# One stage for the QKV projections, the shared expert and the routing picks, per 512 tokens, with stationary weights

**Profiler page.** The page is one execution under the profiler, slowest core; times in us unless marked ns, Lnnn a source line. Parts: engine busy times, 40 slices in busy tenths (PEclk is TensorE's granted clock), DMA queues, the critical chain, the costliest instruction groups (busy, mean ns, idle before and its releaser), DMA issues.

```text
span 2762.6 us, 60818 instructions
## 1 busy us (share of the span) xinstructions
PE 2532.0 (92%) x20308; PEld 1612.5 (58%) x20309; DVE 1919.6 (69%) x2893; ACT 1547.6 (56%) x3402; POOL 887.6 (32%) x1154
## 2 busy tenths in 40 slices
PE   6877878899989999998499999999999999999998
PEld 5767868889979999987133333333333333333333
DVE  6653333334435555554699999999999999999994
ACT  3332222223323333332088888888888888888887
POOL 3222333347722222222010151442514425144250
PEclk9997998999989999999599999999999999999999
DMA  8992222234212222222633352533525335254330
GB/s 282 375 366 41 45 38 40 46 77 134 67 54 69 70 69 69 69 66 57 89 75 54 64 102 42 96 75 63 101 42 96 78 60 102 42 96 79 59 73 24
DMA packets 180247, 244.80 MB, mean 89 GB/s; under 512 B 45148, under 2 KB 124188, under 8 KB 180072
## 3 DMA queue, kind: packets, MB, share of 16 engines
q1 hardware_dynamic: 150104, 166.47, 27.7%
q0 software_dynamic: 29984, 76.12, 9.4%
HBM read 148.31 MB, written 93.79 MB: 88 GB/s over the span
## 4 chain that ended last, share of the span: by engine, by line
PE 41%; DVE 10%; issue 1%; ACT 0%; SPq 0%; DMA 0%; POOLq 0%; POOL 0%; DVEq 0%
PE p_o L1209 17%; PE p L1199 15%; DVE part L1051 9%; PE p L1186 7%; PE p L1192 1%; DMA k_op<-ali_scratch 0%; ACT probs L1160 0%; PE p L1219 0%; POOLq L964 0%; POOL q_op L963 0%; SPq L910 0%; ACT o_sb L1147 0%; SPq L897 0%; DVE fin L1034 0%; DVE fin L1033 0%
## 5 line engine op out<-in xcount | busy, mean ns | idle before, releaser
L1051 DVE TENSOR_REDUCE part<-p 128x2 f32<-128x1024 f32 x1024 | 1244.1, 1225 | 103.6 <-PE p L1186 93.3
L1160 ACT ACTIVATE probs<-p 128x512 f32<-128x512 f32 x2048 | 1112.7, 597 | 239.4 <-PE p L1199 198.7
L1186 PE MATMUL p<-k_op,q_op 50*128 50x512 f32 x2048 | 760.0, 462 | 42.6 <-DMA k_op<-ali_scratch 32.3
L1199 PE MATMUL p<-q_op,k_op 51*128 51x512 f32 x2048 | 759.5, 451 | 30.8 <-DVE part L1051 26.0
L1209 PE MATMUL p_o<-probs,v_op 128*32 128x256 f32 x8192 | 655.5, 391 | 5.5 <-ACT o_sb L1147 1.6
L1199 PEld LDWEIGHTS p<-q_op,k_op 51*128 51x128 f32 x2048 | 317.4, 185 | 456.4 <-ACT probs L1160 356.7
L711 ACT CAST ht_hi<-pe_h 128x256 fp32r<-128x256 f32 x264 | 98.5, 373 | 597.3 <-PE pe_h L647 515.3
L1209 PEld LDWEIGHTS p_o<-probs,v_op 128*32 128x32 f32 x8192 | 163.1, 108 | 337.0 <-ACT probs L1160 248.7
L1186 PEld LDWEIGHTS p<-k_op,q_op 50*128 50x128 f32 x2048 | 307.4, 188 | 57.6 <-issue 32.4
L749 DVE TENSOR_TENSOR ht_lo<-pe_h,ht_hi 128x256 fp32r<-128x256 f32 x264 | 112.2, 425 | 250.6 <-ACT ht_hi L712 205.2
L616 POOL DMA_INDIRECT xe<-xn_scratch,ids x136 | 129.0, 949 | 409.9 <-DMA ids<-lists_scratch 402.4
(11 more groups left out here) (189 smaller groups left out, 4391.5 us busy)
## 6 DMA issues: line engine op xcount, KB each, us to landing
qk_scratch<-qk_out SPq DMA_DIRECT2D x32, 1024.0 KB, 12.3
k_op<-qk_scratch SPq DMA_DIRECT2D x192, 128.0 KB
q_op<-qk_scratch SPq DMA_DIRECT2D x192, 128.0 KB
yr_scratch<-y SPq DMA_DIRECT2D x136, 128.0 KB
v_scratch<-v_out SPq DMA_DIRECT2D x16, 1024.0 KB, 17.5
v_op<-v_scratch SPq DMA_DIRECT2D x32, 512.0 KB, 9.6
x<-in_x POOLq DMA_DIRECT2D x16, 512.0 KB, 10.0
xn_scratch<-xn POOLq DMA_DIRECT2D x16, 512.0 KB, 8.7
```

Of the source, the lines that this page charges most:

```text
L1051: v.tensor_reduce(part[c_ % 2][:, kh, :, qb], p1[bank][:], AX.X, ALU.max, negate=True).then_inc(s["s1_read"], 1)
L1160: a.activation(probs[kb % 4][:, h], p2[bank2(u, r)][:], ACT.Exp).then_inc(s["s2_read"], 1)
L1186: return t.matmul(p1[bank][:, x], q_op[u][lo:lo + S1_ROWS, pair, q0:q0 + P], k_op[u][lo:lo + S1_ROWS, pair, kh * 512:(kh + 1) * 512], star ...
L1199: t.matmul(p2[bank][:], k_op[u][lo:lo + S2_ROWS, pair, kb * P:(kb + 1) * P], q_op[u][lo:lo + S2_ROWS, pair, half * HQ:(half + 1) * HQ], st ...
```

**Starting point.**

| what | value |
|---|---|
| time, median of 3 runs | 2770.62 us (2765.98 to 2773.03) |
| time of the profiled execution | 2764.21 us |
| span of its profile | 2762.6 us |
| PE busy | 2532.0 us, 92% |
| DVE busy | 1919.6 us, 69% |
| ACT busy | 1547.6 us, 56% |
| POOL busy | 887.6 us, 32% |
| DMA traffic | 244.80 MB, mean 89 GB/s |

**Computes.**

```python
# x: (8, 1024, 256) float32; T = 8192 tokens, D = 256, H = 16 heads of 16
xn = layernorm(x)
def attn(x, W_kqv):                      # ALiBi bias, softmax over 1024 keys
    k_, q_, v_ = split(x @ W_kqv.T, 3)
    score = einsum('bhsd,bhnd->bhsn', q, k) / sqrt(D) + bias
    return einsum('bhsn,bhnd->bhsd', softmax(score), v)
def ffn(x, ...):                         # E = 8 experts, K = 2, F = 352; shared expert of width 2 * 352
    scores = softmax(x @ gate_w.T)
    topk_w, topk_i = top_k(scores, 2);  topk_w = topk_w / topk_w.sum(-1) * 2.5
    y = sum over the two picked experts of topk_w * (silu(x @ w_gate[e]) * (x @ w_up[e])) @ w_down[e]
    return y + (silu(x @ sw_gate) * (x @ sw_up)) @ sw_down
out = x + attn(xn, W_kqv) + ffn(xn, ...)
```

**Modification.**

`project` and the shared expert become one stage, `front`. For each tile of 512 tokens it makes q and k, the values, and the shared expert's hidden values with the weights stationary and the 512 tokens moving, so the hidden values come out in the layout that the second product wants. It picks the experts for the tile, counts, and scatters the tile's token numbers. x and its transposed copy stay on chip, and the base (x plus the shared expert) is stored from there. All first products share a ring of four PSUM banks. The loops of this stage are unrolled. The routed experts' raw weights are loaded in the first eight tiles, and are split into high and low parts by ACT and DVE between this stage and the routed one. The table of the tiles is computed there too; the last part of it (`rows_of_y`) runs on GpSimd after the last gather.

```diff
@@ -117,33 +117,30 @@
                 return early_ctx.enter_context(nc.sbuf_tensor(name, shape, dt))
 
             keep.update(
-                staging=(sb("gu32", [P, KD, GU]), sb("dn32", [P, DN])),
-                shared_gu=[sb(f"shared_gu_{h}", [P, KD * NS * GU], F32R) for h in ("hi", "lo")],
-                shared_dn=[sb(f"shared_dn_{h}", [P, NS * DN], F32R) for h in ("hi", "lo")],
-                slot_i=sb("slot_i", [P, 2, NBLK], I32),
-                token=sb("token", [P, NBLK], I32),
+                raw_gu=sb("wgu_lo", [P, KD * E * GU], F32R),
+                raw_dn=sb("wdn_lo", [P, E * DN], F32R),
+                raw_in=kernel_ctx.enter_context(nc.semaphore("raw_in")),
             )
+            front(nc, keep, scratch, x, wqkv, gate_wt, sw_gate, sw_up, sw_down, w_gate, w_up, w_down,
...
+def front(nc, keep, scratch, x, wqkv, gate_wt, sw_gate, sw_up, sw_down, w_gate, w_up, w_down, ident_in, tri_in, ali):
     with ExitStack() as ctx:
         sb, ps, sem = stage(nc, ctx, keep)
         ident, logits, pick, slot, count, em8 = (keep[k] for k in ("ident", "logits", "pick", "slot", "count", "em8"))
-
-        w32, w_hi, w_lo = (sb(n, [P, KD, 3 * D + E], t) for n, t in (("w32", F32), ("w_hi", F32R), ("w_lo", F32R)))
+        raw_gu, raw_dn = keep["raw_gu"], keep["raw_dn"]
+        FS = NS * F
...
+        p_u = ps("p_u", [P, 4, TT])
+        p_y = ps("p_y", [P, TB, D])
+
...
+        KINDS = ["qk"] * 4 + ["v"] * 4 + ["g", "u"] * 3 + ["r"] + ["g", "u"] * 2 + ["m"]
+        READ_LAST = {"qk": "dve", "v": "act", "g": "act", "u": "dve", "r": "dve", "m": "dve"}
+        NU = len(KINDS)
+        FIRST_U = {"qk": 0, "v": 4, "r": 14}
+        G_AT, U_AT = (8, 10, 12, 15, 17, 19), (9, 11, 13, 16, 18, 19)
+
...
+            load_x(0)
             sp.dma_start(ident[:], ident_in).then_inc(s["const_in"], 16)
             sp.dma_start(tri[:], tri_in).then_inc(s["const_in"], 16)
+            load_x(1)
+            load_x(2)
             sp.dma_start(scratch["ali"], ali).then_inc(s["ali_st"], 16)
...
+            for n in range(2):
+                store_xn(n)
+            for n in range(NT):
+                for c in range(4):
+                    sp.wait_ge(*u_done("dve", n, c))
+                    sp.dma_start(scratch["qk"][:, c * P:(c + 1) * P, n * TT:(n + 1) * TT].rearrange("h p t -> p h t"),
+                                 qk_out[c][:].bitcast(F32)).then_inc(s[f"qk_st{c}"], 16)
+                if n:
+                    store_base(n - 1)
+                sp.wait_ge(*u_done("act", n, 7))
+                sp.dma_start(vr[n], v_out[:].rearrange("p b h c -> p b (h c)")).then_inc(s["v_st"], 16)
+                if n + 3 < NT:
+                    load_x(n + 3)
+                if n == 4:
+                    sp.wait_ge(s["s_lo_ok"], 2)
+                    sp.wait_ge(s["w_lo_ok"], 1)
+                if n < E:
+                    load_expert(sp, keep, n, w_gate, w_up, w_down, raw_in)
+                if n + 2 < NT:
+                    store_xn(n + 2)
...
+            pool.wait_ge(s["zero_st"], 16)
+            for n in range(NT):
+                if n + 2 < NT:
                     power(n + 2)
-                    store(n + 2, u)
-                    if not (isinstance(n, int) and n + 4 >= NT):
-                        load(n + 4, u)
-
-            steps(pool, NT, 2, tile, apart=4)
-            pool.wait_ge(s["split_hi"], 3 * NS)
-            for i in range(NS):
-                for src, hi, lo in parts[i]:
-                    g.tensor_tensor(lo, src, hi.bitcast(F32), ALU.subtract).then_inc(s["split"], 1)
-            pool.wait_ge(s["split"], 3 * NS)
+                pool.wait_ge(s["slot_ok"], n + 1)
+                for k in range(2):
+                    for b in range(TB):
+                        g.indirect_dma_start(
+                            scratch["lists"], bass.IndirectOffsetOnAxis(slot_c[n % 2][:, k, b:b + 1], 0),
+                            token[:, n * TB + b:n * TB + b + 1], None).then_inc(s[f"scat{n % 2}"], 16)
 
...
+            def gate(n, ch):
+
+                j = n * SC + ch
+                use = n * NU + U_AT[ch]
+                if ch == SC - 1:
+                    dve.wait_ge(s["gated_ok"], n + 1)
+                else:
+                    dve.wait_ge(*u_done("act", n, G_AT[ch]))
+                dve.wait_ge(s["u_ps"], use + 1)
+                if j >= 2:
+                    dve.wait_ge(s["h_hi_ok"], j - 1)
+                if j == 0:
+                    dve.wait_ge(s["zero_st"], 16)
+                rows = slice(SL, P) if ch == SC - 1 else slice(0, P)
+                v.tensor_tensor(h_sb[j % 2][rows], p_u[rows, use % 4], gated[j % 2][rows],
+                                ALU.mult).then_inc(s["u_dve"], 1)
+
+            def split_h(n, ch):
+                j = n * SC + ch
+                dve.wait_ge(s["h_hi_ok"], j + 1)
+                if j >= HR:
+                    dve.wait_ge(s["dn_ps"], j - HR + 1)
+                rows = slice(SL, P) if ch == SC - 1 else slice(0, P)
+                v.tensor_tensor(h_lo[j % HR][rows], h_sb[j % 2][rows], h_hi[j % HR][rows].bitcast(F32),
+                                ALU.subtract).then_inc(s["h_lo_ok"], 1)
+
+            def choose(n):
+
+                dve.wait_ge(s["logit_ok"], TB * (n + 1))
+                lg = logits[:, n * DT:(n + 1) * DT].rearrange("p (b e) -> p b e", e=E)
+                for k in range(2):
+                    src = lg if k == 0 else lt[:]
+                    mine = pick[:, k, n * TB:(n + 1) * TB]
+                    c.link(v.tensor_reduce(top[:], src, AX.X, ALU.max))
+                    c.link(v.tensor_tensor(cmp_a[:], src, wide(top), ALU.is_equal))
+                    c.link(v.tensor_tensor(cmp_b[:], cmp_a[:], em, ALU.mult))
+                    c.link(v.tensor_reduce(mine, cmp_b[:], AX.X, ALU.min))
+                    c.link(v.tensor_tensor(chosen[:, k], em, wide(mine), ALU.is_equal))
+                    if k == 0:
+                        c.link(v.scalar_tensor_tensor(lt[:], chosen[:, 0], -1e30, lg, ALU.mult, ALU.add))
+                v.tensor_tensor(both[:].rearrange("p e b -> p b e"), chosen[:, 0], chosen[:, 1],
+                                ALU.add).then_inc(s["both_ok"], 1)
+
+            def place(n):
+
+                use = n * NU + FIRST_U["r"]
+                dve.wait_ge(s["u_ps"], use + 1)
+                before = p_u[:, use % 4, 0:DT].rearrange("p (e b) -> p b e", e=E)
+                total = p_u[:, use % 4, DT:2 * DT]
+                flat = lambda a: a[:].rearrange("p e b -> p (e b)")
+                c.link(v.tensor_tensor_scan(flat(run), flat(carry), total, 0.0, ALU.mult, ALU.add))
+                c.link(v.tensor_tensor(flat(offs), flat(run), total, ALU.subtract))
+                c.link(v.tensor_tensor(offs[:], offs[:], region[:, :, None].to_broadcast([P, E, TB]), ALU.add))
+                v.tensor_tensor(pos[:], before, offs[:].rearrange("p e b -> p b e"), ALU.add).then_inc(s["u_dve"], 1)
+                c.link(v.tensor_tensor(region[:], region[:], run[:, :, TB - 1], ALU.add))
+                dve.wait_ge(*u_done("dve", n, FIRST_U["r"]))
+                if n >= 2:
+                    dve.wait_ge(s[f"scat{n % 2}"], 16 * 2 * TB * (n // 2))
+                for k in range(2):
+                    c.link(v.tensor_tensor(cmp_a[:], pos[:], chosen[:, k], ALU.mult))
+                    c.link(v.tensor_reduce(slot[:, k, n * TB:(n + 1) * TB], cmp_a[:], AX.X, ALU.add))
+                v.tensor_copy(slot_c[n % 2][:], slot[:, :, n * TB:(n + 1) * TB]).then_inc(s["slot_ok"], 1)
+
...
+            for n in range(NT):
+                for ch in range(4):
+                    split_qk(n, ch)
+                if n:
+                    finish(n - 1)
+                else:
+                    dve.wait_ge(s["s_hi_ok"], 2)
+                    v.tensor_tensor(s_gu[1][:], s32, s_gu[0][:].bitcast(F32), ALU.subtract).then_inc(s["s_lo_ok"], 1)
+                    v.tensor_tensor(s_dn[1][:], d32, s_dn[0][:].bitcast(F32), ALU.subtract).then_inc(s["s_lo_ok"], 1)
+                choose(n)
+                for ch in range(SC):
+                    if ch == 3:
+                        place(n)
+                    gate(n, ch)
+                    if ch == 3 and n + 2 < NT:
+                        moments(n + 2)
+                    if ch == 4 and n + 2 < NT:
+                        normalise(n + 2)
+                    split_h(n, ch)
+                    if ch == 1 and n + 1 < NT:
+                        split_x(n + 1)
+            finish(NT - 1)
+            v.tensor_tensor(count[:], region[:], region0[:], ALU.subtract)
 
         @block.scalar
         def _(act):
...
+            def by_weights(n, use, ws, c0):
+
+                xs = (xt_hi[n % 2], xt_lo[n % 2])
+                products(bank(use), [lambda k, w=w: w[:, k, c0:c0 + P] for w in ws],
+                         [lambda k, w=w: w[:, k] for w in xs]).then_inc(s["u_ps"], 1)
+
+            def hidden(n, ch):
```

(185 more changed lines are left out.)

333 lines of the change are left out of this document (154 added, 179 removed).

**Outcome.** Run time went down by 5.3%.

The changed kernel takes 2624.83 us (median, 2617.22 to 2633.72) against 2771.82 us of the kernel before on the same chip, a ratio of 0.947 (95% interval 0.9449 to 0.9492): about 147 us faster. The profiled execution took 2628.21 us, with a span of 2626.6 us.

What follows compares the result with a forecast made beforehand. It took the old projection as bound by transfers and the undisturbed shared expert by PE. Sixteen tiles (576 us) plus 28 us start gave about 604 us; first routed matmul near 641 us, 135 us earlier; forecast 2638 us, range 2595 to 2695.

Steps and rivals of the forecast that it cites:

- every 184 ns beside GpSimd's scatters: Old shared expert stage: 652 matmuls in 120 us, 184 ns each, while GpSimd scatters; 136 ns each undisturbed.
- the prediction's 0.48 ns a column: Undisturbed shared expert stage: 136 ns a matmul for a mean of 282 moving columns, or 0.48 ns a column.
- the merged tile at 34.5 us: TensorE's work in one merged front tile: 71,900 columns at 0.48 ns, 34.5 us.
- 36 us for fear of DVE: Merged tile: DVE's about 26 us plus up to 5 us lost beside each scatter burst comes close, so 36 us taken.
- the prediction had 28 us: Front part: 28 us of start added to 576 us for 16 tiles, about 604 us.
- The seam before the routed experts: Between front and routed stages: 23 us of weight splitting beside 22 us of table, then 11 us of ids, gather and transposes.
- 3 had been foreseen: Routed stage and attention: unchanged but for some 3 us of the late GpSimd steps.
- The rival in which each merged tile waits on its chain: Front stage: chain through the ring of four banks takes over 44 us a tile, about 2790 us; chance of slower 0.04.

**Why the prediction was right, and what in it was off.**

The forecast was 2638 us, with 2595 to 2695 us around it, and the kernel took 2624.8 us. The main cause of the gain is that TensorE, which waited or ran at a lowered clock in much of the projection and shared expert stages, now works through them without a gap (busy in 479.7 of the 480 us from 60 to 540 us): the front part ends its last matmul at 569.2 us instead of 764.7 us, 195 us earlier. Three parts make up 188 us of this (the other 7 us lie in the old shared stage's run-up, from its first product at 222.8 us to its first second product at 231.9 us), and a fourth takes back 50 us.

1. **The scatters no longer hold up TensorE: 99 us, the largest part.** The prediction read from the windows that the shared stage issued a matmul every 184 ns beside GpSimd's scatters and every 136 ns without them, and from idle time that no producer explained that the bursts did it. With the scatters alone left out of the old kernel, its shared stage took 433.1 us. With them it took 532.2 us on the first chip, hence the 99 us; on the chip of that run it took 563.1 us, so they cost 130 us there, and the size of this part depends on the chip. With them left out of the changed kernel, the merged tiles went from 531.2 to 530.8 us. The delays beside a burst are there still (ACT waits up to 2.3 us for a q or k product with "remote" as the releaser, the profile's word where it shows no work of this core that ended the wait), but they no longer reach TensorE in the tiles; what is left is the wait for the last scatters at the stage's end, and in all they cost the changed kernel about 9 us there. The old stage could pass them on because every job of 3.4 us went through single buffers from TensorE to ACT, DVE, TensorE, ACT and DVE again. The pauses also cost clock. TensorE's transposes of the hidden values, behind a pause and without one:

```profile
413.85 0.90 PE L647 MATMUL pe_h<-ident,h_sb 128*128 128x128 f32 x3 [2.67 <-DVE h_sb L744]
611.73 0.49 PE L647 MATMUL pe_h<-ident,h_sb 128*128 128x128 f32 x3
```

The granted clock from 480 to 600 us was 0.90, where without the scatters it was 1.00. That the second product now comes two chunks behind the first one, with its own ring of three, is the likely reason why nothing shows in the tiles; it was not tried alone. The ring of four banks is not the reason: with two, a tile took 35.0 us instead of 33.97 us. Which part of the chip delays ACT and DVE beside a burst is open too.

2. **A merged tile is shorter than its two halves were: 65 us.** The sixteen projection tiles came every 10.85 us on average (9.4 to 10.9 us at first, 11.1 us from 58 us on), and eight undisturbed jobs of the shared expert took 27.2 us, together 38.05 us; the merged tile takes 33.97 us. About 18 of the 65 us are time that TensorE had lost to the projection's transfers, 4 MB a tile at a DMA share of 1.03: with a quarter of them left out, the eleven later tiles took 18 us less, 9.5 us each. They are now spread over the longer tile. About 31 us are TensorE work that is gone, the h transposes and the second turning of x: 4,096 columns a tile, at the prediction's 0.48 ns a column. The other 16 us were not split further. The prediction had put the merged tile at 34.5 us by counting columns at 0.48 ns, which was right to 2%, and then at 36 us for fear of DVE. DVE was busy 61% of the time and TensorE never waited for it. This step was too high by 32 us over 16 tiles.

3. **Picking and reloading between the stages are gone: about 24 us.** The front part's time beyond its 16 tiles was 49 us up to the first shared product and is 26 us; the prediction had 28 us.

4. **The seam before the routed experts takes 61 us, not 11: the step that was sized too small.** The prediction had 37 us for it, from 23 us of splitting beside 22 us of table and 11 us of loading and gathering (these give 34 us; it does not say what the other 3 us are). Each of these was near by itself, but the splitting and the table do not run side by side. The table took 40.0 us, because GpSimd stood still while DVE subtracted: one addition of 136 elements took 13.24 us. With the subtractions left out, it took 0.46 us, the table 21.4 us, and the seam 47 us. The Trainium skill has the rule, in "SBUF — State Buffer", section "Who interferes with whom": a DVE instruction with two inputs in SBUF contends with a GpSimd instruction that reads SBUF. The trace agrees in kind, at 40.0 against 21.4 us; that one GpSimd step lost 13 us over many DVE instructions in a row, no single one of them longer than 1.63 us, goes further than a wait for the instruction in progress. Another 10 us lie in front of the table: the last matmul ends at 569.2 us, the last store of the base is issued at 570.5 us, and GpSimd starts at 579.1 us. The prediction left that out. About half of it is a wait for the last scatters: with the scatters left out of the changed kernel, GpSimd started 3.8 us after that store, and with them, on the same chip, 10.3 us after it.

5. **After the seam 9 us were lost, and 3 had been foreseen.** These are 15 us lost in attention less 6 us won in the routed stage (521.3 us instead of 527.1 us; its length varied by as much between runs in which nothing in it was changed). GpSimd's renumbering of the slots after the last gather ends at 1156.2 us, 4.4 us after the end of the routed stage's last matmul, where nothing was left to do before. In addition the first 56 us of attention's steady part run at a granted clock of 0.72, against 0.96 in the same 56 us before, with 399 matmuls instead of 505, or 11 us of work. TensorE is idle in the first 33 to 36 us of both kernels' attention, and the clock is at 0.50, the lower of its two levels, all through the 49 us behind them, with TensorE busy in 30 of these, so it is the recovery that came later. The Trainium skill says in "TensorE: Matmul & The Clock Gate", section "Part 1: The HAM clock gate", that a block of the chip sets this clock by how busy TensorE has been recently; the trace agrees with that, and it does not tell why the recovery took longer in two of the profiles of the changed kernel (0.72 and 0.76), less without the scatters (0.86) and not without the subtractions (0.93). This stays open.

The errors of steps 2 and 3 (35 us too high) and of steps 4 and 5 (about 30 us too low) nearly cancelled, so the total was closer than its terms: that it came within 13 us was in part luck. Of these 13 us about 8 come from taking the gain off the median of 2770.6 us, while the terms were read from a profile of 2762.6 us.

The rival in which each merged tile waits on its chain of product, high part, low part and second product, and takes over 44 us, did not come about, with tiles of 33.97 us: the same chain is there, but it lies two chunks, some 7 us of TensorE work by its columns, ahead of its use.

**What to carry to other kernels.**

When a stage bound by transfers stands in front of one bound by TensorE, making both in one loop over the same tile gives the first stage's idle time back, and the count of columns at the rate of an undisturbed window tells the new stage's time to 2%. Look for windows in which the same work goes at two rates: here 99 us lay in the difference. They went although the helpers got no faster and the delays beside a burst stayed; the likely cure is the work between a product and its use. A difference of this kind can be a matter of the chip: 99 us on one and 130 us on another. Look also at what a stage waits for at its very end: the last scatters still cost 9 us there. When work that was hidden is moved to a seam, price it with all of it running together: 20 us of DVE's two-input subtractions and 21 us of GpSimd's small steps, started together, took 40 us.

**What the runs showed of the hardware.**

- GpSimd steps on 136 values that take 0.46 to 0.63 us alone took 2.10, 4.93 and 13.24 us while DVE ran two-input subtractions on SBUF back to back. The same three steps came out at 2.11, 4.93 and 13.23 us on another chip.
- Bursts of eight indirect scatters of 4 bytes a row delayed ACT and DVE, which neither issue nor wait for them: from 240 to 600 us ACT's step on the transposed hidden values waited 68.4 us in 12 waits with the releaser "remote", and without the scatters such waits vanish from the shared stage. Which part of the chip does this is open.
- With every index of the gathers at the same row, the 136 routed blocks took 554 us, in both kernels, instead of 511 to 517 us.
